# Scattering expert results to token order, with two chunks of the shared feed-forward behind the experts

**Trace summary.** The page is one execution under the profiler, slowest core; times in us unless marked ns, Lnnn a source line. Parts: engine busy times, 40 slices in busy tenths (PEclk is TensorE's granted clock), DMA queues, the critical chain, the costliest instruction groups (busy, mean ns, idle before and its releaser), DMA issues.

```text
span 346.3 us, 6482 instructions
## 1 busy us (share of the span) xinstructions
PE 305.5 (88%) x2244; PEld 280.1 (81%) x2244; DVE 212.3 (61%) x510; ACT 150.2 (43%) x359; POOL 139.6 (40%) x158
## 2 busy tenths in 40 slices
PE   8898988999999999999999999899989999997000
PEld 8888978999999999999999998799867777775000
DVE  2986787677776776867888657786433323332126
ACT  3754656667666666657555532332322222221000
POOL 1471525665557475474644644273000000000573
PEclk9999999999999999999999999999999999999555
DMA  7911955330704215050261001054001212110222
GB/s 254 307 69 42 316 184 189 95 158 2 253 0 158 95 30 220 0 189 0 85 245 38 3 0 32 0 157 135 17 30 58 66 61 62 61 47 32 73 79 68
DMA packets 18567, 33.84 MB, mean 98 GB/s; under 512 B 2860, under 2 KB 12524, under 8 KB 17516
## 3 DMA queue, kind: packets, MB, share of 16 engines
q1 hardware_dynamic: 17644, 31.13, 27.0%
q0 software_dynamic: 896, 2.36, 2.1%
HBM read 26.92 MB, written 6.55 MB: 97 GB/s over the span
## 4 chain that ended last, share of the span: by engine, by line
PE 67%; DVE 15%; issue 6%; ACT 4%; POOL 4%; DMA 2%; SPq 0%; ACTq 0%; POOLq 0%; DVEq 0%
PE ps L403 13%; PE ps L404 11%; PE ps L405 11%; PE ps L796 11%; PE ps L819 6%; PE ps L505 4%; DVE prob L1199 4%; PE ps L544 3%; POOL ygot L1764 2%; PE ps L567 2%; PE ps L413 2%; ACT ax L862 2%; DMA region<-in_x 2%; PE ps L808 2%; PE ps L776 1%
## 5 line engine op out<-in xcount | busy, mean ns | idle before, releaser
L1764 POOL DMA_INDIRECT ygot<-result_scratch,pos x10 | 10.2, 1016 | 88.0 <-DMA result_scratch<-yrow 85.2
L796 PE MATMUL ps<-we,xcol 128*128 x128 | 43.1, 460 | 0.9 <-DVE xcol L1560 0.9
L403 PE MATMUL ps<-hT,qks 128*128 128x288 f32 x128 | 39.8, 311 | 0.0
L405 PE MATMUL ps<-hT,qks 128*128 128x288 f32 x128 | 37.7, 295 | 0.0
L404 PE MATMUL ps<-hT,qks 128*128 128x288 f32 x128 | 37.7, 295 | 0.0
L1678 POOL TENSOR_TENSOR prob<-prob,rsum 108x648 f32<-108x648 f32 x15 | 19.1, 1271 | 41.9 <-DVE rsum L1214 41.9
L862 ACT ACTIVATE qkT<-ps 128x288 f32<-128x288 f32 x64 | 26.1, 411 | 16.2 <-PE ps L405 16.1
L1574 DVE TENSOR_TENSOR ehid<-ps,esil 128x352 f32<-128x352 f32 x16 | 8.4, 525 | 37.3 <-PE ps L796 26.2
L1057 ACT ACTIVATE esil<-ps 128x352 f32<-128x352 f32 x16 | 7.4, 464 | 51.6 <-PE ps L796 51.6
L796 PEld LDWEIGHTS ps<-we,xcol 128*128 128x128 f32 x128 | 22.5, 190 | 8.7 <-issue 1.1
L862 ACT ACTIVATE oT<-ps,cst 128x288 fp32r<-128x288 f32 x32 | 16.1, 502 | 23.1 <-PE ps L405 23.1
(11 more groups left out here) (188 smaller groups left out, 920.9 us busy)
## 6 DMA issues: line engine op xcount, KB each, us to landing
we<-in_wexp SPq DMA_DIRECT2D x8, 1088.0 KB, 5.3
qk_raw<-in_wqk SPq DMA_DIRECT2D x8, 512.0 KB, 7.3
v_raw<-in_wv SPq DMA_DIRECT2D x8, 256.0 KB, 2.7
o_raw<-in_wo SPq DMA_DIRECT2D x8, 256.0 KB, 2.5
slot_scratch<-zero SPq DMA_DIRECT2D x1, 2048.0 KB, 8.7
xrow<-slot_scratch SPq DMA_DIRECT2D x16, 128.0 KB, 2.1
result_scratch<-yrow SPq DMA_DIRECT2D x16, 128.0 KB, 1.7
region<-in_x SPq DMA_DIRECT2D x4, 384.0 KB, 6.2
```

Source lines behind the costliest of these rows:

```text
L403: nc.tensor.matmul(o, lhs[0], rhs[0], start=first, stop=False)
L405: return nc.tensor.matmul(o, lhs[1], rhs[0], start=False, stop=last)
L796: l = nc.tensor.matmul(ps[:, 2 * i + j % 2, 0:HID], xcol[:, j % 2, k, :], we[:, bass.ds(e * EW + (2 * i + k) * HID, HID)], start=k == 0, s ...
L1764: G.indirect_dma_start(ygot[0:n, i, t, :], None, ys_dram, bass.IndirectOffsetOnAxis(pos[0:n, c:c + 1], 0), bounds_check=SLOTS - 1).then_in ...
```

**Old kernel.**

| what | value |
|---|---|
| time, median of 3 runs (lowest to highest) | 349.82 us (349.24 to 350.52) |
| the profiled execution's own time | 348.13 us |
| its span | 346.3 us |
| PE busy | 305.5 us (88%) |
| DVE busy | 212.3 us (61%) |
| ACT busy | 150.2 us (43%) |
| POOL busy | 139.6 us (40%) |
| chain that ended last | PE 67%, DVE 15%, issue 6%, ACT 4%, POOL 4%, DMA 2% |

**Computes.**

```python
def _L0_ffn_ref(x, Wg, W1, W2, W3, Ws1, Ws2, Ws3):
    xf = x.reshape(-1, c)                       # 576 tokens, c = 256
    router = xf @ Wg                            # 8 experts
    top_logits, idx = jax.lax.top_k(router, 2)
    probs = jax.nn.softmax(top_logits.astype(jnp.float32), axis=-1).astype(x.dtype)
    w = jnp.zeros((n, E), x.dtype).at[jnp.arange(n)[:, None], idx].add(probs)
    h = jax.nn.silu(jnp.einsum('tc,ech->eth', xf, W1)) * jnp.einsum('tc,ech->eth', xf, W2)
    y = jnp.einsum('eth,ehc,te->tc', h, W3, w)  # hidden 352 per expert
    hs = jax.nn.silu(xf @ Ws1) * (xf @ Ws2)     # shared hidden 704
    y = y + (hs @ Ws3).reshape(b, t, c)
    return y

h = _L0_tok_ref(...)
h = _layernorm(h + _L0_attn_ref(h, ...), axis=-1)
h = _layernorm(h + _L0_ffn_ref(h, ...), axis=-1)
```

**Patch.** The scratch rows that hold a token on its way to a slot become 258 wide: one number on each side of the 256 values. The scatter of choice 0 writes a row's token number in front of it, that of choice 1 writes the token number plus 576 behind it; the other ends hold 1048576. From the two and a spare row number, VectorE takes the smallest as the place of each slot's result in a result scratch in token order. GpSimd scatters each expert tile's 128 results there after the tile, and at the end SyncE reads them back with 5 ordinary transfers in place of 10 indirect gathers.

`EARLY = STEPS - 4 = 8`: 8 of the 12 shared steps stay ahead of the experts, the other 4 (chunks 4 and 5) run behind them. Their down product gives rows (tokens x 256) in PSUM, one bank for each token tile. On top of it TensorE adds h (a product with the identity) and the two gated choices (products with diagonal matrices of the gates, which ScalarE makes during the experts). VectorE takes statistics and normalizes from PSUM.

```diff
+EARLY = STEPS - 4
+XW = D + 2
+ROW_BANK = (5, 7, 4, 6, 0)
...
-            sp.dma_start(xs_dram.rearrange("(p r) d -> p r d", r=SLOT_TILES),
-                         zero[:, :].unsqueeze(1).broadcast_to([P, SLOT_TILES, D])).then_inc(xs_zero, 16)
+            sp.dma_start(xs_dram.rearrange("(r p) d -> p r d", p=P),
+                         zero[:, :].unsqueeze(1).broadcast_to([P, SLOT_TILES, XW])).then_inc(xs_zero, 16)
...
-            for j in range(SLOT_TILES):
-                if j + X_RING < SLOT_TILES:
-                    sp.wait_ge(pe_x, j + 1)
-                    load_rows(j + X_RING)
-                sp.wait_ge(y_row, j + 1)
-                sp.dma_start(ys_dram[P * j:P * j + P, :], yrow[:, j % 3, :]).then_inc(ys_stored[j % 3], 16)
+            for j in range(SLOT_TILES - X_RING):
+                sp.wait_ge(pe_x, j + 1)
+                sp.wait_ge(slot_ready, j + 1)
+                load_rows(j + X_RING)
+            for r in range(3):
+                sp.wait_ge(ys_stored[r], 16 * len(range(r, SLOT_TILES, 3)))
+            choices = ys_dram[0:2 * TOK, :].rearrange("(i n) d -> n i d", i=2)
+            for t in range(TILES):
+                sp.dma_start(ygot[0:TROWS[t], :, t, :], choices[P * t:P * t + TROWS[t], :, :]).then_inc(ld_y[t], 16)
...
-            for v in range(4, STEPS):
+            for v in range(4, EARLY):
                 up(v)
                 down(v - 2)
...
-            down(STEPS - 2)
+            down(EARLY - 2)
             pe.wait_ge(owner_ready, 1)
             pe.wait_ge(ld_we, 16 * EXPERTS)
             x_transposes(0)
             e_next = expert_of(0)
-            down(STEPS - 1)
+            down(EARLY - 1)
...
+            def rows_down(c, t):
+                n = TROWS[t]
+                if t == 0:
+                    pe.wait_ge(lo_3, c + 1)
+                pe.wait_ge(dve_hl, 2 * c + (1 if t < 2 else 2))
+                if c == EARLY // 2:
+                    row_bank_free(t)
+                l = mm3(ps[0:n, ROW_BANK[t], 0:D], [a[:, tcols(t)] for a in hidden_rows], [a[:, c % 2, :] for a in w3s],
+                        c == EARLY // 2, False)
+                l.then_inc(pe_rows, 1)
...
+                nc.tensor.matmul(ps[0:n, ROW_BANK[t], 0:D], ident[0:n, 0:n], h[0:n, t, :], start=EARLY == STEPS, stop=False)
...
+            def add_choices(t):
+                n = TROWS[t]
+                if t == 0:
+                    pe.wait_ge(diag_ready, 2 * TILES)
+                pe.wait_ge(ld_y[t], 16)
+                for i in range(2):
+                    l = nc.tensor.matmul(ps[0:n, ROW_BANK[t], 0:D], diag[0:n, i, t, 0:n], ygot[0:n, i, t, :],
+                                         start=False, stop=i == 1)
+                l.then_inc(pe_sum, 1)
+
+            last = CHUNKS - 1
+            up(EARLY, 0, (0,))
             hidden_transposes(SLOT_TILES - 1)
+            up(EARLY, 0, (1,))
             expert_down(SLOT_TILES - 1, e_last)
+            up(EARLY + 1)
+            up(EARLY + 2)
+            for t in range(4):
+                rows_down(last - 1, t)
+            up(EARLY + 3)
+            rows_down(last - 1, 4)
+            rows_down(last, 0)
+            rows_down(last, 1)
+            for t in range(TILES):
+                add_h(t)
+            for t in range(2, TILES):
+                rows_down(last, t)
+            for t in range(TILES):
+                add_choices(t)
...
+            def gate(i, t):
+                if i == 0 and t == 0:
+                    act.wait_ge(weight_part, 3)
+                copy(diag[:, i, t, :], ident[:, :], prb[:, t, 2 + i:3 + i]).then_inc(diag_ready, 1)
...
+                V.scalar_tensor_tensor(slot[:, j:j + 1], xrow[:, r, 0:1], xrow[:, r, XW - 1:XW], spare[:, j:j + 1],
+                                       ALU.min, ALU.min).then_inc(slot_ready, 1)
...
+                V.bn_stats(bns[0:n, t, 0, :], ps[0:n, ROW_BANK[t], 0:D]).then_inc(stat4, 1)
...
-                    G.indirect_dma_start(xs_dram, bass.IndirectOffsetOnAxis(pos[0:n, c:c + 1], 0), h[0:n, t, :], None,
-                                         bounds_check=SLOTS - 1).then_inc(scattered, 16)
-            for r in range(3):
-                pool.wait_ge(ys_stored[r], 16 * len(range(r, SLOT_TILES, 3)))
-            for t in range(TILES):
-                for i in range(2):
-                    n, c = TROWS[t], TILES * i + t
-                    G.indirect_dma_start(ygot[0:n, i, t, :], None, ys_dram, bass.IndirectOffsetOnAxis(pos[0:n, c:c + 1], 0),
-                                         bounds_check=SLOTS - 1).then_inc(ld_y[t], 16)
+                    G.indirect_dma_start(xs_flat, bass.IndirectOffsetOnAxis(pos[0:n, c:c + 1], 0),
+                                         hx[0:n, t, i:i + 1 + D], None).then_inc(scattered, 16)
+            for j in range(SLOT_TILES):
+                pool.wait_ge(slot_ready, j + 1)
+                pool.wait_ge(y_row, j + 1)
+                G.indirect_dma_start(ys_dram, bass.IndirectOffsetOnAxis(slot[:, j:j + 1], 0), yrow[:, j % 3, :], None,
+                                     bounds_check=2 * TOK + SLOTS - 1).then_inc(ys_stored[j % 3], 16)
```

More of the change, by code:

```diff
@@ L81, in build @@
         nmr = sb("nmr", [P, TILES])
-        h = sb("h", [P, TILES, D])
+        hx = sb("hx", [P, TILES, XW])
+        h = hx[:, :, 1:1 + D]
         lprod = sb("lprod", [P, 2 * HEADS])
@@ L93, in build @@
         topf = sb("topf", [P, TILES, 2])
+        spare = sb("spare", [P, SLOT_TILES])
         iota = sb("iota", [P, EXPERTS])
@@ L101, in build @@
         firsts = rconst[:, 5 * EXPERTS + EXPERTS * EXPERTS:].rearrange("p (j e) -> p j e", e=EXPERTS - 1)
-        over = sb("over", [P, EXPERTS, 5])
         ntile = sb("ntile", [P, EXPERTS])
-        ahead = sb("ahead", [P, EXPERTS, EXPERTS])
         base = sb("base", [P, EXPERTS])
         rank = sb("rank", [P, TILES, EXPERTS])
-        place = sb("place", [P, 2, TILES, EXPERTS])
         pos = sb("pos", [P, 2 * TILES], U32)
-        past = sb("past", [1, SLOT_TILES, EXPERTS - 1])
         owner = sb("owner", [1, SLOT_TILES], U32)
@@ L128, in build @@
             tri = sb("tri", [P, P], home=first)
-            zero = sb("zero", [P, D], home=first)
+            zero = sb("zero", [P, XW], home=first)
         xr = region[:, :].rearrange("p (t f) -> p t f", t=TILES)
@@ L164, in build @@
         yT = sb("yT", [P, DC, TOK])
-        xrow = sb("xrow", [P, X_RING, D])
+        xrow = sb("xrow", [P, X_RING, XW])
         xcol = sb("xcol", [P, 2, DC, P])
@@ L171, in build @@
         ygot = sb("ygot", [P, 2, TILES, D])
+        diag = sb("diag", [P, 2, TILES, P])
+        slot = sb("slot", [P, SLOT_TILES], U32)
+        over = sb("over", [P, EXPERTS, 5])
+        ahead = sb("ahead", [P, EXPERTS, EXPERTS])
+        place = sb("place", [P, 2, TILES, EXPERTS])
+        past = sb("past", [1, SLOT_TILES, EXPERTS - 1])
         ps = ctx.enter_context(nc.psum_tensor("ps", [P, 8, 512], F32))
         h_dram = nc.dram_tensor("h_scratch", (TOK, D), F32, kind="Internal").ap()
-        xs_dram = nc.dram_tensor("slot_scratch", (SLOTS, D), F32, kind="Internal").ap()
-        ys_dram = nc.dram_tensor("result_scratch", (SLOTS, D), F32, kind="Internal").ap()
+        xs_dram = nc.dram_tensor("slot_scratch", (SLOTS, XW), F32, kind="Internal").ap()
+        xs_flat = xs_dram.rearrange("s d -> (s d)").unsqueeze(1)
+        ys_dram = nc.dram_tensor("result_scratch", (2 * TOK + SLOTS, D), F32, kind="Internal").ap()
         ld_const = sem("ld_const")
@@ L298, in build @@
         y_row = sem("y_row")
-        y_gate = sem("y_gate")
+        slot_ready = sem("slot_ready")
+        diag_ready = sem("diag_ready")
+        pe_rows = sem("pe_rows")
+        pe_sum = sem("pe_sum")
         ld_we = sem("ld_we")
@@ L706, in up @@
                     pe.wait_ge(*((lo_12, c + 1) if c < 2 else (lo_12b, c - 1)))
-                if v >= 2:
+                if v >= 2 and v not in (EARLY, EARLY + 1):
                     pe.wait_ge(act_sil, v - 1 + 4 * it)
                 for i in halves:
-                    if v >= 2 and i == 1:
+                    if v == EARLY:
+                        pe.wait_ge(e_sil, SLOT_TILES - 1 + i)
+                    elif v == EARLY + 1:
+                        pe.wait_ge(e_hid, SLOT_TILES - 1 + i)
+                    elif v >= 2 and i == 1:
                         pe.wait_ge(dve_h, v - 1 + 4 * it)
@@ L723, in down @@
                     l = mm3(ps[:, 4 + 2 * (v % 2) + k, 0:HALF], [a[0:m, cs, P * k:P * k + P] for a in w3s],
-                            [a[0:m, v % 2, :] for a in hh], c == 0, c == CHUNKS - 1)
+                            [a[0:m, v % 2, :] for a in hh], c == 0, v >= EARLY - 2)
                 l.then_inc(pe_dn, 1)
@@ L769, in x_transposes @@
                 if j == 0:
-                    pe.wait_ge(dve_h, STEPS - 1)
+                    pe.wait_ge(dve_h, EARLY - 1)
                 elif j == 1:
@@ L775, in x_transposes @@
                 for k in range(DC):
```

(103 more changed lines are left out.)

**After the run.** Run time went down by 2.8%.

The changed kernel takes 339.51 us (median of 4, 338.95 to 340.63) against 349.53 us before (median of 4, 348.03 to 350.52). The ratio is 0.9721, 95% interval 0.9677 to 0.9765: faster. The profiled execution took 339.73 us, its span is 337.9 us; TensorE is busy 317.9 us (94%, before 88%).

A forecast was written before the change was run, and what follows sets the result against it. TensorE was taken to bound the kernel until 319.0, then idle 27.3 us. Experts ending 3.8 us earlier, 11.5 us added from 315.2, then gated products, norm and store gave 336.7, 9.6 us less: 340.0 us, range 334.5 to 344.0.

The forecast's parts named there:

- The tail of 27.3 us with TensorE idle: From the last expert product's end at 319.0 to the span's end at 346.3; the change puts TensorE work there.
- The experts were to start only 5.8 us earlier: Ahead of the experts: 9.6 us of shared steps removed, but the first row load holds the start until about 241.2.
- expected to stand 3.8 us there: At the first expert transpose: TensorE would be ready at 237.4 and stall until about 241.2 for the first row load.
- The wait was to cost 2 us more through the clock: First expert tile: the 3.8 us stall should halve TensorE's clock, adding an estimated 2 us.
- The work behind the experts: After the expert products: four up products 6.4 us, thirty row matmuls 3.5, five products with h 2.2; sum 11.5 us.
- the first gated product's start: In the tail: the work behind the experts, 11.5 us from 315.2, ends at 326.7, then the gated products follow.
- second to last product: End of the expert stage: expert products were to end 3.8 us earlier; one up part fills the last product's 0.7 us hole.
- The five products with h: In the tail on TensorE: five float32 products at 0.43 us each, 2.2 us.
- the ten gated ones: End of the tail: ten gated products on TensorE take 4.3 us, overlapping VectorE's five tiles at 1.1 us.
- The last scatter and the reload: Behind the last row copy: about 3.4 and 2.5 us, hidden beneath TensorE's work behind the experts.
- The end: End of the span: last statistics from 332.0, norm 334.2, output store 2.5 us, end near 336.7, 9.6 us less.
- the filling of TensorE's idle tail: Behind the last expert product: shared work moved from ahead of the experts into the 27.3 us where TensorE idles.

**Why the prediction was right, and what it left unsaid.**

The main cause of the 10 us is the way back of the expert results. Before, ten indirect gathers of 1.3 us each began after the last store (322.8 to 335.7 in the profile), with the first reciprocal root that the last norm needs in GpSimd's queue behind them. In the change, GpSimd scatters each tile while the experts run, and only one scatter and an ordinary reload are left behind the last tile. With this part alone, all shared steps ahead and the sums on VectorE, the kernel took 341.18 us, 7.8 us under its runs of before by the medians and 6.6 by the ratio (0.981, interval 0.973 to 0.989). The sums on TensorE alone gave 346.73 us, 2 us less than before (0.994, 0.990 to 0.998); both together 340.66 us (0.973, 0.965 to 0.981).

The prediction was 340.0 us with a range of 334.5 to 344.0; measured were 339.51 us. Its steps in turn:

- The tail of 27.3 us with TensorE idle was where the change acts. Right: from the last row copy to the end of the span it was 27.3 us before and 20.9 after.
- The experts were to start only 5.8 us earlier, not 9.6, because the first row load, behind the ten token scatters, would land at about 241.2. Right in the mechanism: the first transpose came at 242.0, 5.0 us earlier, and the trace names the row load as what ended the wait. TensorE was expected to stand 3.8 us there and stood 1.6, since in that execution its clock was low from 216.2 to 226.4 and it came later itself. That hardly moved the start, which the load decides: the load was issued at 239.7, and at 239.6 where the clock held.
- The wait was to cost 2 us more through the clock. The clock did fall, from 243.5 to 246.9. With 24 products that nobody reads put across the wait it held, and the stretch from the first expert transpose to the last copy of expert rows took 72.6 in place of 74.9 us: 2.4 us. In a kernel without them, which came so late that it stood only 0.2 us, the clock held as well, and the stretch took 73.3 us. So the term has about the right size; each of these is one profile.
- The work behind the experts was put at 11.5 us and the first gated product's start at 326.7. It was 328.2, 1.5 us later: 1 us because the experts ended later than expected (their second to last product came 2.9, not 3.8 us earlier), the rest in small gaps. The five products with h took 2.5 us (2.2 expected) and the ten gated ones 4.6 (4.3 expected).
- The last scatter and the reload, put at 3.4 and 2.5 us, were to be hidden beneath that work. Right: no wait of TensorE for them is in the trace. They take longer than was put down: with all shared steps ahead of the experts, where TensorE does wait for them, the first gated product started 6.6 us behind the start of the last row copy (321.98 to 328.60), not 5.9.
- The end was put at 336.7 of span; it was 337.9, so the saving in the profiled span was 8.4 us and not 9.6, while the medians differ by 10.0.

What failed is how the gain was shared out. The prediction put the filling of TensorE's idle tail first and never asked what the shorter way back does without it. With all shared steps ahead of the experts the kernel took 340.66 us against 339.51, with overlapping intervals. The two moved chunks bring 1.2 us in the medians and 0.1 us by the ratios to the runs of before beside each (0.9725 and 0.9721), which the intervals don't tell from nothing. The traces show where their gain goes: the last row copy comes 5.0 us earlier (321.98 to 316.97), but the tail grows from 17.7 to 20.9 us. Without the moved work TensorE waits 4.35 us for the reload; with it, the time from the end of the last expert product to the first gated one is 11.3 us (316.9 to 328.2) in place of 6.7 (321.9 to 328.6), so it overfills that wait. The gated products start at 328.19 in place of 328.60. What the moved work does bring is the clock: those products take 4.6 in place of 6.4 us, since TensorE has no wait ahead of them.

Part of the 5.0 us is chance too: the clock was low from 216 on in both profiles. That delays the experts when all steps stand ahead of them (last copy at 321.98, and at 319.60 in a kernel with all steps ahead whose clock held), and is mostly hidden under the wait for the rows when they don't. Against a kernel whose clock held, the moved chunks bring the last copy forward by only 2.6 us. With the gathers kept, the same moved chunks were worth 4.6 us (342.17 against 346.73 us, ratios to before 0.979 and 0.994): there the tail is GpSimd's, 24.5 against 23.9 us, and TensorE's work in it costs next to nothing. And with one chunk behind the experts, neither the wait at their start nor more than a wait of 0.9 us in the tail is left; that kernel took 338.45 us, a little under the change, within what the intervals can't separate.

The low clock from 216 comes and goes with the same instructions. Those of TensorE up to there are the same in all these kernels, and of eight profiles it is missing in three: the kernel before, the one with only the sums moved to TensorE, and the changed kernel with the 24 extra products, which come later than 216. The mean granted clock from 214 to 232 was 1.00 in these three and between 0.62 and 0.91 in the other five. The kernel before differs from run to run too, 347.5 to 349.0 us at a mean granted clock of 0.964 and 352.1 to 352.6 at 0.946; whether it is by the same stretch isn't shown, as those slower runs have no profile, nor is it shown whether the change makes the stretch more frequent. The Trainium skill, "TensorE: Matmul & The Clock Gate", section "Part 1: The HAM clock gate", says that the gate's activity window is free-running, so that the number of slow products at a kernel's start varies from run to run of one kernel. The traces here show a fall, not a start, that comes in some profiles and not in others; that it has the same reason isn't shown.

**What to carry to other kernels.**

When results must be reordered at the end, scatter each piece to its final place as it is made, and read it back in order: only the last piece's round trip is then left, where a gather at the end puts every piece behind the last store. Look too at what else stands in the queue of the engine that issues the gathers. Work moved into an idle tail is worth what the tail's new chain leaves free: size it to the remaining wait (here about 4 us), and check that the start it frees isn't held by something else, here the scatter of the tokens and the first row load behind it.

**What the runs showed of the hardware.**

- An indirect transfer of 128 rows keeps GpSimd 1.0 us and the next follows 1.3 us behind the last, also when nothing waits. From issue to landing each takes longer: 128 rows of 256 numbers (128 KB) scattered to DRAM landed in a median of 2.4 us, ten gathers of such rows in 2.8 us. The Trainium skill, "DMA: Bandwidth & Descriptors", section "Anatomy of one DMA — SWDGE (gpsimd) path", gives a fixed cost of about 2 us, mostly the receipt of the completed write, with the movement of the bytes on top. The 2.4 us are near that; how they divide isn't shown.
- TensorE's clock fell while the engine was counted as fully busy. In the changed kernel it fell at 216.2, in the half-width shared products that stand between two groups of the router's products of 8 columns each (213.4 to 215.5 and from 216.8; busy time by stretch):

```profile
215.00:216.00 1.00, 1.00 (x9) 0.92 (x9) 0.00 (x0) 0.20 (x1) 0.00 (x0) 1.00 0.64 242
216.00:217.00 1.00, 1.00 (x8) 0.97 (x7) 0.29 (x1) 0.98 (x2) 0.00 (x0) 0.61 0.08 25
217.00:218.00 1.00, 1.00 (x6) 1.00 (x7) 0.00 (x0) 0.79 (x2) 0.00 (x0) 0.50 0.00 0
```

  It stayed at the lower level for some 10 us, in the other four profiles that show it for 3 to 14 us. With all steps ahead of the experts and 10 us of it, the first expert transpose came at 249.97, without it at 247.58: 2.4 us. That the small products are the reason was not tried.
- In the tail of the kernel before, the clock fell 2.0 us behind the last product (319.0 to 321.0); with the new order alone it fell 3.6 us behind it (319.84 to 323.5). With all steps ahead and the sums on TensorE it stood at 1.00 through a wait of 4.35 us without a product (to 328.60) and fell only at 329.1, when the products had started again. So the fall did not come at a fixed time behind the last product.
